# Rotary products of a transformer layer: all on VectorE instead of shared between VectorE and GpSimd

**Trace summary.** How to read it: one execution, slowest core, us unless ns; L and a number is a source line. 1 busy time by engine, 2 the same in 40 slices (tenths; PEclk the granted TensorE clock), 3 DMA queues, 4 the chain that set the end, 5 groups by cost and what they waited for, 6 DMA issues and landing times.

```text
span 193.8 us, 3864 instructions; the slowest of 8 cores (191.2 to 193.8 us)
## 1 busy us (share of the span) xinstructions
PE 163.4 (84%) x1266; PEld 109.4 (56%) x1266; DVE 134.6 (69%) x494; ACT 130.0 (67%) x404; POOL 80.6 (42%) x98
## 2 busy tenths in 40 slices
PE   6699769799999899979695969996799487898863
PEld 4474346555675655754374848653256376677652
DVE  0237773787658556997999774742989999886552
ACT  2335986879796467569941885399686688632863
POOL 0060954616554403672598250000737879440000
PEclk9856957999999999999999999999799969999999
DMA  5998500000000000200020000000020200000000
GB/s 144 265 322 288 194 0 0 0 3 0 0 5 0 0 2 3 54 2 2 3 54 0 3 0 3 0 0 2 2 54 0 56 2 3 2 0 3 0 27 27
DMA packets 2963, 7.39 MB, mean 38 GB/s; under 512 B 512, under 2 KB 1280, under 8 KB 2816
## 3 DMA queue, kind: packets, MB, share of 16 engines
q1 hardware_dynamic: 2656, 6.63, 11.4%
q10 hardware_dynamic: 288, 0.53, 1.2%
HBM read 5.84 MB, written 0.26 MB: 32 GB/s over the span
## 4 chain that ended last, share of the span: by engine, by line
PE 51%; DVE 24%; ACT 12%; issue 7%; DMA 3%; POOL 1%; DVEq 0%; ACTq 0%; POOLq 0%
PE ps_t L435 7%; PE ps_v L455 5%; PE ps_d L555 5%; PE ps_d L538 5%; DVE prob_local L806 4%; PE ps_d L600 4%; DVE probT L826 4%; PE ps_s L404 4%; PE ps_d L521 4%; DMA wmod<-in_wmod 3%; PE ps_v L475 3%; DVE rot L266 2%; PE ps_d L581 2%; DVE rsq L919 2%; ACT prob_causal L633 2%
## 5 line engine op out<-in xcount | busy, mean ns | idle before, releaser
L359 POOL TENSOR_TENSOR rot<-raw,table 128x512 f32<-128x512 f32 x16 | 21.6, 1352 | 40.4 <-DVE raw L929 40.4
L342 POOL TENSOR_TENSOR prob_causal<-prob_causal,inv_causal 128x256 f32<-128x256 f32 (+1 forms) x32 | 25.7, 826 | 24.4 <-DVE inv_causal L833 24.4
L633 ACT ACTIVATE prob_causal<-prob_causal,nmx_causal 128x128 f32<-128x128 f32 x64 | 28.4, 447 | 8.6 <-DVE nmx_causal L791 8.3
L826 DVE COPY probT<-ps_t 128x384 f32<-128x384 f32 (+1 forms) x40 | 24.3, 607 | 11.8 <-PE ps_t L435 11.5
L641 ACT ACTIVATE prob_local<-prob_local,nmx_local 128x128 f32<-128x128 f32 x64 | 24.9, 394 | 8.0 <-DVE nmx_local L806 7.9
L555 PE MATMUL ps_d<-w_qkv,hs 128*128 128x512 f32 x48 | 25.5, 645 | 1.3 <-DVE hs L857 0.6
L348 POOL TENSOR_TENSOR prob_local<-prob_local,inv_local 128x512 f32<-128x512 f32 x16 | 16.7, 1050 | 16.4 <-DVE inv_local L837 16.4
L435 PE MATMUL ps_t<-tables,prob_causal 128*128 128x128 f32 x96 | 18.2, 302 | 2.7 <-DVE probT L826 2.6
L581 PE MATMUL ps_d<-tables,rot 128*128 128x128 f32 x64 | 15.9, 288 | 5.3 <-POOL rot L266 3.3
L435 PEld LDWEIGHTS ps_t<-tables,prob_causal 128*128 128x128 f32 x96 | 11.2, 149 | 13.8 <-issue 11.8
L806 DVE CUSTOM_DVE_ANT_0 prob_local<-ps_s,masks,rn 128x128 f32<-128x128 f32 x64 | 18.3, 345 | 0.3 <-PE ps_s L420 0.2
(11 more groups left out here) (113 smaller groups left out, 364.8 us busy)
## 6 DMA issues: line engine op xcount, KB each, us to landing
w_qkv<-in_wqkv SPq DMA_DIRECT2D x1, 1536.0 KB, 13.9
vl<-vl SPq DMA_DIRECT2D x8, 128.0 KB, 2.3
w<-in_w SPq DMA_DIRECT2D x1, 768.0 KB, 15.9
w_v<-in_wv SPq DMA_DIRECT2D x1, 512.0 KB, 7.9
w_oa<-in_wo_a SPq DMA_DIRECT2D x1, 512.0 KB, 9.4
w_ol<-in_wo_l SPq DMA_DIRECT2D x1, 512.0 KB, 14.8
wmod<-in_wmod ACTq DMA_DIRECT2D x1, 384.0 KB, 6.7
w<-in_w SPq DMA_DIRECT2D x1, 384.0 KB, 15.5
```

Source lines behind the costliest of these rows:

```text
L342: last = nc.gpsimd.tensor_tensor(p, p, inv[0][:, two, t:t + 1].broadcast_to(p.shape), ALU.mult)
L359: nc.gpsimd.tensor_tensor(rot1[s][:, n, :].rearrange("p (a h d) -> p a h d", a=2, d=DH), raw[s][:, n, :].rearrange("p (a h d) -> p a h d", ...
L633: A(p[:, cols], p[:, cols], ACT.Exp, scale=-1.0, bias=nmx[0][:, slot, t:t + 1], accum_out=sums[0][:, slot, t:t + 1]).then_inc(exped, 1)
L826: V_.tensor_copy(probT[m][:, i % NPT[m], :], ps_t[:, 0:n]).then_inc(kept, 1)
```

**Timings so far.**

- time, median of 3 runs: 195.62 us (195.02 to 196.78)
- profiled execution, its time: 195.6 us
- its span on the slowest core (of 8: 191.2 to 193.8): 193.8 us
- mean granted clock of TensorE, by core: 0.938 to 0.973
- TensorE matmul busy: 163.4 us (84%)
- VectorE busy: 134.6 us (69%), 494 instructions
- ScalarE busy: 130.0 us (67%)
- GpSimd busy: 80.6 us (42%), 98 instructions

**Reference program.**

```python
q = l2norm(q) * qs
k = l2norm(k) * ksc
q = q * cos * scale + rotate_half(q) * sin * scale      # rotate_half: concatenate([-x2, x1])
k = k * cos / scale + rotate_half(k) * sin / scale
o = local_attention(q, k, v)                            # windows of 64, each looks at itself and the one before
x = x + o.transpose(0, 2, 1, 3).reshape(b, n, INNER) @ wo
...                                                     # layer norm, gated MLP, residual
```

**Change tried.** The cosine product and the whole sine product of each unit are done on VectorE, each as one operation of 512 columns; the sine reads `raw` with the two halves of each head swapped by a negative step. They form machines of their own there (`x` for sequence `a`, `y` for `b`), and GpSimd has no part in them. One semaphore, `l_rot`, stands for `l_cos` and `l_sin`. The orders of all four engines are new.

```diff
 ORDER = {
     "pe": (
-        "aaaaasaasaatstttbtstvtbttvtbbtstbbtvtstbtbtvtstaaataaatvtstaatavtabbtbbtatatvtabbtaatavabbabsbaabbsb"
-        "btbbtvbtaabtsvbbaasatatvtbbatavabbaaabbaabbaabbabbabbaabbsbababsbtsbtbvtstaatvtaatvatbabvaabbabaabab"
+        "aaaaasaasaatstbtbttvbtbstbtbtvtstbbtaatvtstaaatatvtstaatatvtstattvtbbatbbatatvtabtbaatavabbsbabasbbb"
+        "tbtbtbvbbsbbaatsvtaatavatbbtaavabbaaabbaaabbaababbbabbabbsbbaabbsbbtsttvstaatvtaatvatbbavabbababaaab"
         "bbbbb"),
...
     "dve": (
-        "aaaammmmarmmmramrmkmrkmkmrmkmrkmrkmbrkbkmmkmbrmkrmkmmkmbrkrmkmmkmrrkmkmakmrmrkakkaaakkaaakaaaaaabaaa"
-        "ammbrbbmbmkrbbbbkrbbbbcrkbbbbbkmmcramrkmrkrcakkcaaababaaabbabaaabaaaabababaaabmbbbbbmbbrbbmmrkbbrmbr"
-        "kmrckrmkmkrckrakckacabaaaabbbbbb"),
+        "aaaammmmarmmmrmamkrmkmrkmbrkbrmkmmkmbrrkmkmmbkmrrkmkmmkmrrkmkmakmmrkrmkmmkmarkrkakaaakaaxkxxxkaaaaaa"
+        "xbxxxmmbmrmbrbbkrkbbbbybybyybkbbyyyycrmmkrmrcmkakrrckakcaaababaaaaaabxabbaxbaxxaabaabxbxxbxbbybbyyybm"
+        "bmbbyyyyrrmmkrmkrmkrcmrkmkrckrakckacabaaabbabbbb"),
     "pool": (
-        "lllnlnnnnnnnnnnnnnnnaaaannbnbnbbnnnnaaaabbnbnbnnnnnn"),
+        "lllnlnnnnnnnnnnnnnnnnnnnnnnnnnnnnnnn"),
...
+        def halves(x):
+
+            return x.rearrange("p (a h b d) -> p a h b d", a=2, b=2, d=DH // 2)
+
-        def sine(engine, done, s, l, n, lo, hi):
+        def sine(engine, done, s, l, n):
 
             engine.tensor_tensor(
-                rot2[s][:, n, :].rearrange("p (a h d) -> p a h d", a=2, d=DH)[:, :, :, lo:lo + DH // 2],
-                raw[s][:, n, :].rearrange("p (a h d) -> p a h d", a=2, d=DH)[:, :, :, hi:hi + DH // 2],
-                table[:, l, n % NT, 1, :, lo:lo + DH // 2].rearrange("p a (b d) -> p a b d", b=1)
-                .broadcast_to([P, 2, HL // 2, DH // 2]), ALU.mult).then_inc(done, 1)
+                halves(rot2[s][:, n, :]), halves(raw[s][:, n, :])[:, :, :, ::-1],
+                table[:, l, n % NT, 1].rearrange("p a (o b d) -> p a o b d", o=1, b=2).broadcast_to(
+                    [P, 2, HL // 2, 2, DH // 2]), ALU.mult).then_inc(done, 1)
...
-            def cosines(s):
-
-                pool.wait_ge(tabled, DEPTH * NT * 3)
-                for l in range(DEPTH):
-                    for n in range(NU):
-                        pool.wait_ge(S["l_raw"][s], l * NU + n + 1)
-                        pool.wait_ge(S["l_rawk"][s], l * NU + n + 1)
-                        nc.gpsimd.tensor_tensor(
...
-                        sine(nc.gpsimd, S["l_cos"][s], s, l, n, DH // 2, 0)
-                        yield
-
-            follow("pool", l=scales(), n=norms(), a=cosines(0), b=cosines(1))
+            follow("pool", l=scales(), n=norms())
...
-                    need("l_cos", s, 2 * k + 2)
-                    need("l_sin", s, k + 1)
+                    need("l_rot", s, 2 * k + 2)
...
-                for step, n in ((sums, 0), (sums, 1), (bound, 0), (refine, 0), (keys, 0), (keys, 1), (sums, 2), (sines, 0), (sums, 3),
-                                (bound, 1), (sines, 1), (refine, 1), (keys, 2), (keys, 3), (sines, 2), (sines, 3)):
+                for step, n in ((sums, 0), (sums, 1), (bound, 0), (refine, 0), (keys, 0), (keys, 1), (sums, 2), (sums, 3),
+                                (bound, 1), (refine, 1), (keys, 2), (keys, 3)):
                     step(n)
                     yield
+
+            def rotary(s):
+                dve.wait_ge(tabled, DEPTH * NT * 3)
+                for k in range(DEPTH * NU):
+                    l, n = k // NU, k % NU
+                    need("l_rawk", s, k + 1)
+                    V_.tensor_tensor(
+                        rot1[s][:, n, :].rearrange("p (a h d) -> p a h d", a=2, d=DH),
+                        raw[s][:, n, :].rearrange("p (a h d) -> p a h d", a=2, d=DH),
+                        table[:, l, n % NT, 0].rearrange("p a (b d) -> p a b d", b=1).broadcast_to(
+                            [P, 2, HL // 2, DH]), ALU.mult).then_inc(S["l_rot"][s], 1)
+                    yield
+                    sine(V_, S["l_rot"][s], s, l, n)
+                    yield
```

More of the change, by code:

```diff
@@ L85 @@
     "pe": (
-        "aaaaasaasaatstttbtstvtbttvtbbtstbbtvtstbtbtvtstaaataaatvtstaatavtabbtbbtatatvtabbtaatavabbabsbaabbsb"
-        "btbbtvbtaabtsvbbaasatatvtbbatavabbaaabbaabbaabbabbabbaabbsbababsbtsbtbvtstaatvtaatvatbabvaabbabaabab"
+        "aaaaasaasaatstbtbttvbtbstbtbtvtstbbtaatvtstaaatatvtstaatatvtstattvtbbatbbatatvtabtbaatavabbsbabasbbb"
+        "tbtbtbvbbsbbaatsvtaatavatbbtaavabbaaabbaaabbaababbbabbabbsbbaabbsbbtsttvstaatvtaatvatbbavabbababaaab"
         "bbbbb"),
     "act": (
-        "aaaaaaeaeeeeekeeeeaebkeeecbekecbbbbeekeecbebeekeceeekeceeaeekcaaakcaaaaacaaabbaeabbebbbebbebbbebbeae"
-        "eaaabbaabaabaaababaabbbbaebabbebeeebbeeeaaaabbbb"),
+        "aaaaaaeaeeeaekeebeebekeebbbbceeekebcebeeekceeekeceeakeeceaekeecaaakacaaaacaababaeebbebbbebbbbbbbeeee"
+        "aaaabbaaaababaaaabbabbbbbaabbbeebbeeeeeeaaababbb"),
     "dve": (
-        "aaaammmmarmmmramrmkmrkmkmrmkmrkmrkmbrkbkmmkmbrmkrmkmmkmbrkrmkmmkmrrkmkmakmrmrkakkaaakkaaakaaaaaabaaa"
-        "ammbrbbmbmkrbbbbkrbbbbcrkbbbbbkmmcramrkmrkrcakkcaaababaaabbabaaabaaaabababaaabmbbbbbmbbrbbmmrkbbrmbr"
-        "kmrckrmkmkrckrakckacabaaaabbbbbb"),
+        "aaaammmmarmmmrmamkrmkmrkmbrkbrmkmmkmbrrkmkmmbkmrrkmkmmkmrrkmkmakmmrkrmkmmkmarkrkakaaakaaxkxxxkaaaaaa"
+        "xbxxxmmbmrmbrbbkrkbbbbybybyybkbbyyyycrmmkrmrcmkakrrckakcaaababaaaaaabxabbaxbaxxabaabxbxxbxbbybbyyybm"
+        "bmbbyyyyrrmmkrmkrmkrcmrkmkrckrakckacabaaabbabbbb"),
     "pool": (
-        "lllnlnnnnnnnnnnnnnnnaaaannbnbnbbnnnnaaaabbnbnbnnnnnn"),
+        "lllnlnnnnnnnnnnnnnnnnnnnnnnnnnnnnnnn"),
 }
@@ L256, in build @@
         names = ("ln_xc ln_sq ln_var ln_log ln_rstd ln_xn ln_h qk_ps qz kz v_ps v_sb wo_ps res sh l_qk l_raw l_sq l_ss "
-                 "l_max l_rn l_newton l_rawk l_cos l_sin l_v l_v_sb l_v_mid l_qkT_ps l_qkT w1_ps gg u w2_ps res2 o").split()
+                 "l_max l_rn l_newton l_rawk l_rot l_v l_v_sb l_v_mid l_qkT_ps l_qkT w1_ps gg u w2_ps res2 o").split()
         S = {n: [sem(f"{n}{s}") for s in range(NS)] for n in names}
@@ L902, in bound @@
                     V_.tensor_scalar(ss[s][:, of, :], ss[s][:, of, :], NORM_EPS2, None, ALU.max).then_inc(S["l_max"][s], 1)
[L904 to L910, removed]
                 def refine(g):
@@ L973, in mlp @@
                 yield
-            follow("dve", m=maxima(), k=keeps(), r=inverses(), c=ctx_keeps(),
+            follow("dve", m=maxima(), k=keeps(), r=inverses(), c=ctx_keeps(), x=rotary(0), y=rotary(1),
                    a=sequence(0, start, values, enter, qkv, mlp), b=sequence(1, start, values, enter, qkv, mlp))
```

**Effect.** Faster: a run takes 3.7% less time than it did.

The kernel after takes 188.3 us (median of 4 runs, 187.63 to 189.08), the kernel before 195.4 us: the ratio is 0.9625, 95% interval 0.9564 to 0.9685. The gain is 7.1 us, and the time lies outside the range that was predicted, on its fast side.

The account below looks back on a forecast made before the run. It took VectorE as the limit where the rotary products fall: 195.6 us before, plus 2.9 us VectorE loss, minus 3.3 us TensorE waits and 2.1 us GpSimd queueing, gives 193.1 us, between 189.5 and 198.0 us.

Parts of the forecast that it names:

- The sum, a gain of 2.5 us: Whole kernel: 195.6 + 2.9 - 3.3 - 2.1 = 193.1 us; new orders may shift it by 1% either way.
- 1.3 us of idle time: Two stretches with VectorE nearly full: their idle time takes up 1.3 us of VectorE's added work.
- 3.3 us of TensorE's waits: TensorE: its wait for GpSimd's products, 3.3 us, counted as a gain against VectorE's loss.
- 2.1 us of queueing: GpSimd: normalisations no longer behind cosines feed transposes, copies and context products sooner; half of a 4.3 us wait, 2.1 us.
- VectorE as the limit of the stretches: Stretches holding the rotary products: VectorE limits, busy 12.76 of 13.00 and 17.97 of 19.00 us; TensorE follows.
- The strongest way to the other side: GpSimd's normalisations hold up the new products, none of the 4 us returns: 199.2 us; slower by over 1% had chance 0.27.
- Duration of a moved product: VectorE, 512-column product: 0.69 us, taken from a 512-column copy; 32 of them 22.1 us.
- The raw addition: VectorE: 32 new products of 22.1 us against 13.9 us of half sines removed, 8.2 us more work.
- The relief of VectorE's short operations: VectorE: short operations no longer held up by cosines, 0.25 us for each of 16 units, 4 us back.

Follow-up runs that it names:

- the joined orders: Kernel after, with TensorE, ScalarE and VectorE in the old orders through the causal attention up to sequence a's first local layer, new ones behind: 194.67 us, ratio 0.9967 to before.

**Why the prediction was right in its direction and too small in its size.**

The prediction was 193.1 us, between 189.5 and 198.0 us; measured were 188.3 us.

**The main cause.** Taking the rotary products off GpSimd gains, but of the two sets of orders that were run only in the new one, which finds TensorE other work while VectorE makes them. The four combinations on the chip: old orders and old sharing 195.4 us, old orders with the products moved 199.8 us, new orders with the old sharing 194.9 us, both 188.3 us. The two parts alone add up to 3.9 us of loss (4.4 - 0.5); together they give 7.1 us of gain. With the products moved, the new orders bring TensorE's idle time on the profiled core from 35.0 down to 27.2 us; with the old sharing they leave it where it was (30.4 and 30.8 us). In the new orders the balance is that of two further kernels: with GpSimd's products left out, and only VectorE's half sines made, the time was 183.2 us. Adding GpSimd's products cost 11.7 us, making all of them on VectorE cost 5.1 us, and the difference, 6.6 us, is what the move is worth there.

**The step that failed: a sum made on the path of the kernel before, to which the new orders were to add 1% either way (2 us).** The sum, a gain of 2.5 us, describes the move in unchanged orders, and there the move lost 4.4 us. The new orders were worth 11.5 us with the products moved (199.8 to 188.3 us) and 0.5 us without (195.4 to 194.9 us). So the right direction is in part luck: the term with the most weight was the one left as a margin.

Its other terms can be set beside the two prices in the new orders. Between the kernel with only VectorE's half sines (16 of 0.416 us, 6.7 us) and the kernel after, VectorE gets 15.2 us of work. The prediction had 15.5 us for this (22.1 us less 16 half sines at their shortest, 6.6 us) and put all but 1.3 us of idle time on the path, 14.2 us; measured were 5.1 us. Against it stood what leaves with GpSimd's products: 7.3 us by which the half sines were held up (13.9 - 6.6), 4 us of short operations, 3.3 us of TensorE's waits and 2.1 us of queueing, 16.7 us together; measured were 11.7 us. Both were too large, the one on VectorE by 9.1 us and the one on GpSimd by 5.0 us, which is why the gain came out too small.

**VectorE as the limit of the stretches: borne out for the old orders.** There the moved products made the kernel 4.4 us slower, with VectorE busy 14.83 us of 15 in the worst stretch and TensorE 8.77 us. In the new orders VectorE is just as full in its worst stretch (14.80 us), but TensorE does 11.76 us beside it.

**The strongest way to the other side: its number came, its reason did not.** 199.2 us were given for it, and with the old orders 199.8 us were measured. But it supposed that GpSimd's normalisations hold up the new products and that nothing comes back from VectorE's short operations. In that kernel 31 of the 32 products took about 0.68 us (one took 1.53 us), and 2.9 us came back.

**Duration of a moved product: right.** 0.69 us was taken from a copy of 512 columns; 0.684 us was measured, on all 32. The raw addition was 8.6 us instead of the 8.2 us forecast, since 16 times the median half sine (13.9 us) overstates their sum (13.3 us). The Trainium skill (VectorE: DVE Perf Modes, section "The TRN2 errata — SBUF-src ops pay a fixed extra latency per instruction") gives (N+151)/0.96 ns for a float32 tensor_tensor addition of N columns. For 512 columns that is an estimate of 691 ns, and the products of this trace agree within about 1% at 684 ns.

**The relief of VectorE's short operations: mis-sized, and in part for the wrong reason.** 4 us were estimated for the leaving of the cosines. In the old orders it gave 2.9 us (the durations of VectorE's operations other than the products, added up: 149.5 to 146.6 us), and with the new orders 5.6 us (to 143.9 us), 5.4 us of them in three groups (key scaling and two steps of the inverse norm). The rest was held up by GpSimd's normalisation of probabilities, which the move leaves on GpSimd. In the trace of before an operation on 16 columns takes 1.05 us, from 93.22 to 94.27 us, while a normalisation runs from 93.21 to 94.25 us. The eight operations of that kind took 541 ns on average before, 395 ns with the move alone, 234 ns with the new orders alone, and 175 ns with both.

**What the two engines do to each other, and how much of the gain it is.** With products added on GpSimd whose results nothing used, beside the kernel after, the time rose from 188.3 to 209.8 us and VectorE's two products from 0.68 us each to 1.46 and 0.96 us, 16.9 us in all. How much of the 21.5 us is this holding up is not known: the normalisations stand behind the added products in GpSimd's queue, and TensorE's mean granted clock was 0.918 instead of 0.978. A product of VectorE that began 0.08 us behind one of GpSimd ended 0.54 us after it, and GpSimd's next, begun while VectorE's ran, took 1.06 us instead of 0.73 us; a copy from PSUM at the same time was not touched. By the Trainium skill (SBUF — State Buffer, section "Who interferes with whom") an instruction of VectorE with two SBUF inputs contends with one of GpSimd that reads SBUF, the port pair that they share is "an exclusive lock", and the order of issue decides which of the two waits; this trace agrees. Of the 11.7 us that GpSimd's products cost in the new orders, this holding up of the half sines cannot be the larger part: with VectorE's half sines left out altogether the time fell by 4.2 us, to 190.7 us, and stayed 7.5 us above that with GpSimd's products left out. Those 7.5 us or more are GpSimd's own time for a unit (medians of 1.32 and 0.90 us, one after the other, for which TensorE waited 6.1 us in all) with what it holds up of VectorE's short operations and what it does to the clock; these were not taken apart.

**What stays open.** Which of the changed orders makes the move pay. With the old causal orders in front the second part of the kernel kept its length (109.7 us from the last causal context product to the end, 110.2 us in the kernel after, 116.4 us before), so the gain is made in the orders behind it. With the move alone that part took 120.9 us, with the new orders alone 116.7 us. The causal part was longer in the joined orders (81.0 us) than in either kernel (76.1 and 74.9 us), presumably by the joining, so the worth of its new orders is not known. The order of one engine alone was not tried. TensorE's granted clock, averaged over each core, was 0.955 before (mean of eight cores) and 0.978 after; how much of the 7.1 us it carries was not measured. On the profiled cores TensorE's matmuls are busy 3.3 us less (163.4 to 160.1 us) and TensorE is idle 3.2 us less (30.4 to 27.2 us). Better orders for the old sharing were not looked for either.

**What to carry to other kernels.**

Before splitting elementwise float32 work between VectorE and GpSimd, count VectorE's other operations that take both inputs from SBUF, and its tensor_scalars there: in these traces those with two such inputs, on 16, 256 or 512 columns, were held when they began inside a GpSimd operation, while sums along a row and operations with an input in PSUM were not. Part of the cost shows as longer operations of VectorE (compare the shortest with the mean), and not as waits for GpSimd. Judge a move of work between engines only with the instruction orders remade for it: the same move cost 4.4 us in the orders made for the old sharing and gained 6.6 us in those made for the new one. To price a part, leave it out in the orders that will be used, and not in those of before.

**What the runs showed of the hardware.**

- An operation of VectorE on 16 columns, 0.17 us long by itself, took up to 1.24 us in the kernel before (from 147.10 to 148.34 us, beside a cosine product of GpSimd from 146.86 to 148.31 us), and the half sines on 256 columns up to 1.50 us instead of 0.41 us. The hold met operations with two inputs in SBUF and also a tensor_scalar of 16 columns, which has one (0.54 us in the kernel after, from 88.61 to 89.15 us, beside GpSimd from 88.08 to 89.12 us, instead of 0.17 us).
- It did not meet sums over 512 columns, though their input is in SBUF. 18 of them began during a GpSimd operation, at least 0.15 us before its end (8 in the kernel before, 6 with the new orders and the old sharing, 4 with the unused products), and none took more than 0.02 us above the shortest of its kernel. Nor did it meet operations with an input in PSUM: none of those took more than 0.04 us above its shortest.
- GpSimd was held up less than VectorE: with the unused products its operation on 512 columns took from 1.26 us at its shortest to 1.62 us at its longest, VectorE's on 512 columns from 0.68 to 1.77 us.
- A negative step between the two halves of each head cost nothing: the sine took 0.684 us, as the cosine did (32 operations, 0.680 to 0.687 us).
